# A double-banked recurrence step, expert sums on VectorE out of PSUM, and a causal attention without transposed probabilities

**Trace summary.** One profiled execution on the slowest core, in us unless ns is written; L12 is line 12 of the kernel. 1 busy time (PEld: TensorE's weight loads), 2 busy tenths in 40 slices (PEclk: granted clock), 3 DMA queues, 4 the chain that ended last, 5 costly groups with the idle time before them and its releaser, 6 DMA issues. The chain is left out here.

```text
span 4047.8 us, 44465 instructions
## 1 busy us (share of the span) xinstructions
PE 3422.7 (85%) x13910; PEld 2000.5 (49%) x13910; DVE 2407.1 (59%) x3708; ACT 1425.0 (35%) x2750; POOL 413.2 (10%) x364
## 2 busy tenths in 40 slices
PE   0698998998998987999968888767896979898887
PEld 0466666665666534555544445433343434455553
DVE  7699999999999885777743444521002002555552
ACT  0366666666666423343311111111001101444440
POOL 0110101101101132333300000000000000000000
PEclk9999999999999998999979999978998999666668
DMA  0121111111111124334201111001100010000001
GB/s 21 56 74 57 44 67 63 47 67 60 49 68 60 61 74 167 130 121 154 94 19 52 52 52 52 0 15 35 66 0 26 31 57 3 1 0 0 0 0 42
DMA packets 60448, 206.21 MB, mean 51 GB/s; under 512 B 7953, under 2 KB 8466, under 8 KB 47410
## 3 DMA queue, kind: packets, MB, share of 16 engines
q1 hardware_dynamic: 52562, 162.60, 10.7%
q10 hardware_dynamic: 7776, 42.47, 3.0%
HBM read 160.87 MB, written 44.17 MB: 51 GB/s over the span
## 5 line engine op out<-in xcount | busy, mean ns | idle before, releaser
L884 DVE TENSOR_TENSOR_SCAN S<-dt_arena 128x768 f32<-128x768 f32 x256 | 462.7, 1850 | 1.3 <-issue 1.3
L864 DVE TENSOR_TENSOR_SCAN dt_path<-dt_y,dt_floor 128x512 f32<-128x512 f32 x256 | 334.5, 1349 | 37.6 <-ACT dt_y L835 33.1
L825 PE MATMUL ps<-dt_dh,dt_xh 128*128 128x256 f32 x512 | 183.5, 358 | 91.6 <-DVE ps L875 91.6
L845 ACT ACTIVATE dt_arena<-ps 128x256 f32<-128x256 f32 x512 | 202.2, 524 | 125.0 <-PE ps L825 123.1
L1238 PE MATMUL ps<-gla_wo,gla_yT 128*128 128x512 f32 x544 | 239.0, 593 | 0.8 <-ACT gla_yT L1362 0.8
L647 PE MATMUL ps<-XT,dt_wq 128*128 128x512 f32 x512 | 238.2, 609 | 0.0
L656 PE MATMUL ps<-dt_wg,XT 128*128 128x512 f32 x512 | 230.1, 592 | 0.0
L815 PE MATMUL ps<-dt_dh,dt_xh 128*128 128x256 f32 x512 | 168.0, 328 | 23.9 <-POOL dt_dl L796 13.6
L875 DVE SCALAR_TENSOR_TENSOR ps<-dt_path 128x512 f32<-128x512 f32 x256 | 166.8, 697 | 35.5 <-ACT dt_arena L845 25.9
L2159 PE MATMUL ps<-ident,cau_ev 128*128 128x128 f32 x640 | 137.5, 366 | 57.8 <-DVE cau_ev L2203 55.9
L825 PEld LDWEIGHTS ps<-dt_dh,dt_xh 128*128 128x128 f32 x512 | 98.9, 193 | 144.8 <-DVE ps L875 125.4
(11 more groups left out here) (382 smaller groups left out, 6857.1 us busy)
## 6 DMA issues: line engine op xcount, KB each, us to landing
ahead_qk<-dt_ahead SPq DMA_DIRECT2D x80, 256.0 KB, 2.0
gla_qkT<-ahead_qk SPq DMA_DIRECT2D x16, 1280.0 KB, 6.1
ahead_gate<-dt_ahead SPq DMA_DIRECT2D x64, 256.0 KB, 2.2
gla_dec<-gla_g_dram SPq DMA_DIRECT2D x16, 1024.0 KB, 8.2
gla_sg<-ahead_gate SPq DMA_DIRECT2D x16, 1024.0 KB, 10.4
dt_we<-in_moe_w ACTq DMA_DIRECT2D x13, 1024.0 KB, 4.8
pair_w<-in_a_wqkv SPq DMA_DIRECT2D x8, 1536.0 KB, 6.5
dt_wq<-in_a_wq ACTq DMA_DIRECT2D x9, 1024.0 KB, 4.8
```

The lines of the kernel that those rows point to most:

```text
L825: last = pe.matmul(self.b_bank[:, c], a[:, c, x], b[:, j, c], start=False, stop=(c == C - 1 and n == 3), skip_group_check=True)
L845: last = act.activation(to[:, h].rearrange("p (c i) -> p c i", c=C), rest[:, h, :, :, n], ACT.Copy, scale=-1.0)
L864: last = dve.tensor_tensor_scan(self.path[:, h, 1:], self.y[:, h, :], self.floor[:, 0:1].to_broadcast([P, D]), 0.0, ALU.subtract, ALU.subt ...
L884: dve.tensor_tensor_scan(self.track[:, h, :], self.first[:, p % 2, h], self.second[:, p % 2, h], 0.0, ALU.add, ALU.subtract)
```

**Starting point.**

| what | before |
|---|---|
| median time | 4049.17 us |
| profiled execution, its own time | 4049.61 us |
| its span | 4047.8 us |
| PE busy | 3422.7 us, 85% |
| DVE busy | 2407.1 us, 59% |
| ACT busy | 1425.0 us, 35% |
| POOL busy | 413.2 us, 10% |
| exponentials of the causal attention, first to last start | 3452.2 to 3959.5 us |
| its transposes on PE, first to last start | 3453.8 to 3962.3 us |

**Computes.**

```python
# layer 0: linear attention with step sizes dt, and a mixture of 8 experts (two per token)
dt = softplus(hidden @ Win.T + dt_bias); g = dt * -exp(A_log_bias)
out = einsum('bsh,eho,bse->bso', x, expert_w, w_e)
...
# layer 3: causal attention, 32 heads of 16, 2 sequences of 512 tokens
scores = einsum('bqhd,bkhd->bhqk', xq, xk) * scale
scores = where(causal, scores, -1e30)
probs = softmax(scores)
out = einsum('bhqk,bkhd->bqhd', probs, xv).reshape(B, T, C) @ wo.T
```

**Patch.** In the recurrence the steps alternate between two pairs of PSUM banks and are written by one instruction for both heads, with the sign turned in ScalarE's copies; the projections use two banks in turn instead of four. Beside the softplus, VectorE multiplies each expert product out of PSUM by its routing weight and adds it to G, one after every fifth elementwise instruction. Causal attention first computes all scores of a group only for their maximum, puts the negated maximum as a further row beside the queries, computes the scores again with keys on the partitions, takes the exponential, and multiplies by the values with a column of ones for the sum; the division comes last. The output product has 4 blocks instead of 8, after transposes of its input, and its weights are loaded earlier.

```diff
+    EVERY = 5
+
+    def __init__(self, eng, tmp, beside):
+        self.eng, self.tmp, self.beside, self.n = eng, tmp, beside, 0
+
+    def settle(self):
+
+        self.eng.drain()
+        self.n += 1
+        if self.n % self.EVERY == 0:
+            next(self.beside, None)
...
-        pe.wait_ge(self.copied, i * self.n + u + 1)
-        bank = k.ps[:, s, :]
+        pe.wait_ge(self.copied, i * self.n + u + 1 + self.SLOTS - self.BANKS)
+        bank = k.ps[:, u % self.BANKS, :]
...
+    def later_weights(self, k, act, i, j):
+
+        act.wait_ge(self.projected, KV0 * self.n + (2 * i + j + 1) * self.LATER)
+        self.later_load(k, act, 2 * i + j + 2, j)
...
-    def later_add(self, k, pool, i, j, e, t):
-
-        n = (2 * i + j) * self.LATER + e
-        pool.wait_ge(self.copied, KV0 * self.n + n + 1 + self.SLOTS)
-        pool.tensor_tensor(k.G[:, t, :], k.G[:, t, :], self.out[:, e, 0, :], ALU.add).then_inc(self.summed, 1)
+    def later_sums(self, k, dve):
+
+        for x in range(KV0):
+            for e in range(self.LATER):
+                t = TT - self.LATER + e
+                dve.wait_ge(self.projected, KV0 * self.n + x * self.LATER + e + 1)
+                dve.scalar_tensor_tensor(k.G[:, t, :], k.ps[:, e, :], k.route[:, t, x:x + 1], k.G[:, t, :], ALU.mult, ALU.add).then_inc(self.summed, 1)
+                yield
...
-        self.b_bank = k.ps[:, 6:8, :].rearrange("p b (c h q) -> p (b c) h q", c=2, h=2)
+        self.b_bank = [k.ps[:, b:b + 2, :].rearrange("p b (c h q) -> p (b c) h q", c=2, h=2) for b in (6, 2)]
...
-        rest = self.b_bank.rearrange("p c h (i n) -> p h c i n", n=2)
+        rest = self.b_bank[p % 2].rearrange("p c h (i n) -> p h c i n", n=2)
...
-        for h in range(2):
-            after, before = (self.path[:, h, n:n + D].rearrange("p (c q) -> p c q", c=C) for n in (1, 0))
-            last = dve.scalar_tensor_tensor(self.b_bank[:, :, h, :], after, -1.0, before, ALU.mult, ALU.subtract)
-        last.then_inc(self.step_ready, 1)
+        after, before = (self.path[:, :, n:n + D].rearrange("p h (c q) -> p c h q", c=C) for n in (1, 0))
+        dve.tensor_tensor(self.b_bank[p % 2], after, before, ALU.add).then_inc(self.step_ready, 1)
...
-        dve.wait_ge(self.rest_copied, m + 2)
+        dve.wait_ge(self.rest_copied, m + 3)
...
-                do = Elementwise(dve, [t[:] for t in tmp])
+                do = Elementwise(dve, [t[:] for t in tmp], ahead.later_sums(k, dve))
...
+                    sp.dma_start(wo[:], k.ins["a3_wo"]).then_inc(wo_in, 16)
...
+                                               k.ps[:, 6 + half, :].rearrange("p (a q) -> p a q", a=4), ACT.Copy, scale=by).then_inc(copied, 1)
...
+            HP = 32
+            G = HB * NB
+            SLOTS = 4
+            SCORES, SMALL, SUMS = 4, 6, 7
+            CHUNKS = ((0,), (1,), (2, 3))
...
+                    def best(g, qt):
+                        i, b = where(g)
+                        n = 2 * (TB * g + TB - 1 - qt)
+                        q = slice(b * L + qt * P, b * L + (qt + 1) * P)
+                        for a in range(4):
+                            rows = slice(HP * a, HP * (a + 1))
+                            if n and a % 2 == 0:
+                                pe.wait_ge(best_used, n + a // 2 - 1)
+                            pe.matmul(k.ps[:, a, 0:(qt + 1) * P], QT[rows, i, q], KT[rows, i, b * L:b * L + (qt + 1) * P], start=True, stop=True)
+                        for a in range(4):
+                            last = pe.matmul(k.ps[:, a, qt * P:(qt + 1) * P], identb[:], maskb[:], start=False, stop=True, skip_group_check=True)
+                            if a % 2:
+                                last.then_inc(best_ps, 1)
...
+                    def scores(g, s):
+                        (i, b), (c, hp), n = where(g), divmod(s, 2), 6 * g + s
+                        if s == 0:
+                            pe.wait_ge(q_ready, g + 1)
+                        if n:
+                            pe.wait_ge(e_done, n)
+                        at = 0
+                        for kb in CHUNKS[c]:
+                            N = L - kb * P
+                            for h in range(2):
+                                rows = slice(HP * (2 * hp + h), HP * (2 * hp + h + 1))
+                                pe.matmul(k.ps[:, SCORES + h, at:at + N], KT[rows, i, b * L + kb * P:b * L + (kb + 1) * P],
+                                          qa[rows, g % 2, kb * P:L], start=(at == 0), stop=True, skip_group_check=True)
+                            at += N
+                        at = 0
+                        for kb in CHUNKS[c]:
+                            for h in range(2):
+                                last = pe.matmul(k.ps[:, SCORES + h, at:at + P], maskb[:], identb[:], start=False, stop=True, skip_group_check=True)
+                            at += L - kb * P
                         last.then_inc(sc_ps, 1)
...
+                    def weigh(g, c):
+                        n = 6 * g + 2 * c
+                        if c == 0:
+                            pe.wait_ge(staged, g + 1)
+                            if g:
+                                pe.wait_ge(o_copied, g)
+                        pe.wait_ge(e_done, n + 2)
+                        at = 0
+                        for kb in CHUNKS[c]:
+                            N = L - kb * P
+                            for a in range(4):
+                                last = pe.matmul(k.ps[HP * a:HP * (a + 1), SUMS, kb * P:L], vs[:, g % 2, kb, a, :],
+                                                 ev[:, (n + a // 2) % SLOTS, a % 2, at:at + N],
+                                                 start=(kb == 0), stop=(kb == TB - 1), skip_group_check=True)
+                            at += N
                         last.then_inc(pv_ps, 1)
...
+                    for qt in reversed(range(TB)):
+                        best(0, qt)
+                    turn_top(0)
+                    for g in range(G):
+                        more = g + 1 < G
+                        scores(g, 0)
+                        if more:
+                            best(g + 1, 3)
+                        scores(g, 1)
+                        if more:
+                            best(g + 1, 2)
+                        scores(g, 2)
+                        weigh(g, 0)
+                        scores(g, 3)
+                        if more:
+                            best(g + 1, 1)
+                        scores(g, 4)
+                        if more:
+                            best(g + 1, 0)
+                        scores(g, 5)
+                        weigh(g, 1)
+                        if g:
+                            turn_o(g - 1)
+                        if more:
+                            turn_top(g + 1)
+                        weigh(g, 2)
+                    turn_o(G - 1)
...
+                    def best(g, qt):
+                        n = 2 * (TB * g + TB - 1 - qt)
+                        for h in range(2):
+                            dve.wait_ge(best_ps, n + h + 1)
+                            dve.tensor_reduce(top[:, g % 2, qt, 2 * h:2 * h + 2, HD3], k.ps[:, 2 * h:2 * h + 2, 0:(qt + 1) * P], AX.X, ALU.max,
+                                              negate=True).then_inc(best_used, 1)
...
+                        dve.tensor_tensor(qa[:, g % 2, :], QT[:, i, b * L:(b + 1) * L], k.ps[:, SMALL, :], ALU.add).then_inc(small_used, 1)
...
+                        dve.reciprocal(r[:, g % 2], sums[:, :, :, HD3])
                         dve.drain()
-                        for h in range(2):
-                            e = ev[:, u % 2, h, 0:(UNITS[u][1] + 1) * P]
-                            last = dve.tensor_scalar(e, e, den[:, u % 8, h:h + 1], None, ALU.mult)
-                        last.then_inc(p_ready, 1)
-
-                    with dve.Fori(0, HB) as i:
-                        for u, (b, qt, hp) in enumerate(UNITS):
-                            if u >= 1:
-                                divide(u - 1, i * NU + u - 1)
-                            dve.wait_ge(sc_ps, i * NU + u + 1)
-                            bank = 2 * (u % 2)
-                            dve.tensor_reduce(nm[:, u % 2], k.ps[:, bank:bank + 2, 0:(qt + 1) * P], AX.X, ALU.max, negate=True)
-                            dve.drain()
-                            dve.tensor_scalar(nm[:, u % 2], nm[:, u % 2], scale, None, ALU.mult).then_inc(nm_ready, 1)
-                            if u >= 1:
-                                copy_p(u - 1, i * NU + u - 1)
-                        divide(NU - 1, i * NU + NU - 1)
-                        copy_p(NU - 1, i * NU + NU - 1)
+                        dve.tensor_tensor(O[:, b * TB:(b + 1) * TB, i * 4 * HD3:(i + 1) * 4 * HD3].rearrange("p t (a j) -> p t a j", a=4),
+                                          sums[:, :, :, 0:HD3], r[:, g % 2].unsqueeze(3).to_broadcast([P, TB, 4, HD3]),
```

(103 more changed lines are left out.)

138 lines of the change are left out of this document (55 added, 83 removed).

**Effect.** Run time went down by 5.8%.

The changed kernel takes 3812.32 us (median of 4 runs, 3802.41 to 3818.79) against 4047.51 us before (4 runs). The ratio is 0.9415, with a 95% interval from 0.939 to 0.9441. The profiled execution took 3818.79 us, its span is 3817.0 us, 230.8 us less than the span before.

| stretch | before, us | after, us | difference |
|---|---|---|---|
| span's start to the transposes behind the recurrence | 1384.5 | 1371.0 | -13.5 |
| from there to the memsets behind the softplus | 122.4 | 124.2 | +1.8 |
| from there to the last copy of turned keys and queries in layer 3 | 1936.7 | 1935.9 | -0.8 |
| from there to the first output product of layer 3 | 531.4 | 339.9 | -191.5 |
| from there to the first instruction behind the layer | 59.4 | 33.0 | -26.4 |

What follows compares the result with a forecast made beforehand. The prediction took VectorE as the longest engine in the recurrence and TensorE as the path in causal attention. Its terms, 33 + 3 + 83 + 34 = 153 us off, gave 3896 us, range 3785 to 4020 us.

Steps and rivals of the forecast that it cites:

- the causal attention would be bound by TensorE: Layer 3's causal attention: TensorE is the path; 40 transposes per group of four heads go, but scores are computed twice.
- the term that was mis-sized: Causal attention of layer 3: 27 us per new group against 32 us, 428 us in all, 83 us off.
- the step that the clock decides between gain and loss: Causal attention: a new group takes 37.5 us at the low clock, about 19 at twice it; the old took 32 us.
- the clock would come out higher with fewer waits: Causal attention: the new order has fewer waits, so the clock was put between 0.50 and 1.00, at 27 us per group.
- The low-clock price: New attention group at the low clock: 25 us scores, 10.5 value products, 2 for eight transposes, 37.5 us.
- The value products, set at 10.5 us per group: Causal attention: value products priced by columns like the score products at the low clock, 10.5 us per group.
- The recurrence was forecast 33 us shorter: Layer 0's recurrence: a second pair of banks and one instruction replacing two take 33 us off; scans' waits for ScalarE stay.
- the second pair of banks removes the wait of this write: Layer 0's recurrence: step writes into PSUM waited 35.5 us for copies; a second pair of banks removes most of it.
- The softplus was forecast 3 us shorter: Softplus behind layer 0's recurrence: the sums beside it stay paced by TensorE products, 3 us off.
- The output product was forecast 34 us shorter: Layer 3's output product: halved contraction saves 27 us, earlier weights some 7 us more, 34 us off.
- The way to slower: Clock low through all narrow products, 89 us more, nothing won in the recurrence: about 4104 us; chance of slower 0.06.

**Why the prediction was right in direction and too small.**

The main cause of the 235 us is the scores stage of causal attention: 531.4 us before, 339.9 after. TensorE is the busy engine in it, and its work got shorter: the value products take 54.1 us of its time instead of 159.7, and the transposes 24.2 instead of 137.5; against that the scores, now computed twice, take 190.7 instead of 156.0. A group, four heads of one sequence, took 32 us on the mean before. It now takes 26.2 us at a granted clock of 0.50 and 17.5 us at 1.00. By an estimate from these, 16 groups at 0.50 throughout would make 419 us, 92 less than the 511 before; the higher clock, 0.83 on the mean, brought them to 317.

Two properties of the new order were tested by taking them away. With the products in 128-column pieces the stage took 318.4 us with neighbouring products in different strips of the array (32 of its rows or columns), and 517.1 us with the same pieces head by head. With the products for the next maximum no longer between the score products, the stage took 608.4 us, at a granted clock of 0.50 instead of 0.83. Either loss alone takes nearly all of the gain or more, so the 199 and the 269 us are not to be added: the clock is part of both, and in the second run four heads' products for the maximum also no longer ran at once. What the missing transposes gave was not tested by itself.

- The forecast said that the causal attention would be bound by TensorE: right, it is busy for 295.7 of 317 us. It put a group at 37.5 us at the low clock and 19 at the full one, took 27 between them (428 us in the sum), and so 83 us off. This is the term that was mis-sized: the mean was 19.8 us per group, the price 26.2 at the low clock and 17.5 at the full one. With it fails the step that the clock decides between gain and loss: at either clock a new group is shorter than the 32 us of an old one. That the clock would come out higher with fewer waits was right, 0.83 against 0.67; that the fewer waits are the cause is not shown.
- The low-clock price was wrong because the value products and the products for the maximum were priced by columns at what two heads' score products cost. In the changed kernel four heads' products for the maximum take 2.09 us at the low clock, as long as two heads' score products (2.08 us). The value products, set at 10.5 us per group, took about 5 (1.94 + 1.51 + 1.51).
- The Trainium skill, in "TensorE: Matmul & The Clock Gate", Part 3 on packing small matmuls, says that products in different 32-row or 32-column tiles run concurrently, and gives 3.07 times for four row tiles. The trace agrees in kind: in pieces of 128 columns, four heads' products took 2.82 us head by head and 1.17 us in turn, 2.4 times. The forecast did not use it.
- The recurrence was forecast 33 us shorter and became 13.5 us shorter. In it VectorE writes the steps of a path into PSUM. That the second pair of banks removes the wait of this write was right: with one pair put back, and the projections in four banks again, it waited 44.4 us instead of 11.8. The step of the forecast that failed was to count the removed wait in full: the next scans took 21 us of it back, as they wait for ScalarE's copies, and the single instruction took 164.7 us where the two took 166.8. With the old banks the recurrence took 1382.3 us instead of 1371.0.
- The softplus was forecast 3 us shorter and became 1.8 us longer: a mis-sized small term. That TensorE's products pace it was right: TensorE is busy for 113 of the 124 us, and VectorE waits 13.0 us for the products that it adds up. With the sums put back on ScalarE and GpSimd its tensor_tensor instructions averaged 592 ns instead of 425, and the stretch still took only 121.4 us instead of 124.2.
- The Trainium skill, in "SBUF — State Buffer", "SBUF: two separate sides", says that VectorE and GpSimd share a pair of ports that one of them holds for a whole instruction. The 592 against 425 ns agree with it; that the port is the cause was not isolated here.
- The output product was forecast 34 us shorter, 27 by its halved sum and 7 by the earlier load of its weights. Both came out: from its first product on it was 26.4 us shorter, and the 8.4 us that TensorE waited for the weights before are gone. These 8.4 us are part of the 191.5 us of the stage before it.
- The way to slower, a clock that stays low throughout at 37.5 us per group, did not come about in the changed kernel. In the run with the moved products the clock stayed at 0.50 and a group took 37.6 us, the whole kernel 4087.78 us; that the price is the same is luck, as it has waits in it that the forecast did not count.

The sum of 153 us came out at 235 because the term of the attention was far too small, while that of the recurrence was too large.

What stays open: which work lets the clock fall and rise. In the changed kernel the clock stood at 0.50 for the 26 us from 3614 us on, with TensorE busy for 25.48 of them, and at 1.00 in the 18 us from 3571 us on, with 16.80 busy. The order of the work in them is the same. In the run with the sums put back, whose attention is the same, the clock was 0.50 at other places, in the first two groups and from 3719 to 3760 us, near the end.

**What to carry to other kernels.**

Where heads or experts give products that use only 32 rows or 32 columns, put products of different strips next to each other, and price them by the strips that run together; in the kernel before, with two heads' value products in turn, that shortened the stage by only 16 us. Fill a wait of TensorE with other products even if it is only about 1 us long: here an order with 96 us more of such waits also came with 172 us more of TensorE's time, by a lower clock and by fewer strips at once. A wait that a second buffer removes is counted only after looking at what the waiting engine meets next.

**What the runs showed of the hardware.**

- Long products over 512 columns were no cheaper than pieces of 128: a group took 17.5 us in one form and 17.7 us in the other, both at a granted clock of 1.00.
- A busy TensorE can lose its clock: with the pieces head by head the granted clock went from 1.00 to 0.50 between 3737 and 3750 us, with TensorE busy for 13.00 of the 13 us, and was 0.75 over the stage.
- With the products for the maximum moved, waits of at most 1.2 us, eight in a group of 37.6 us, went with a clock of 0.50 over all of the stage but some 3 us near its start.
- At a granted clock of 0.50 a group took 26.2 us against 17.5 at 1.00, 1.5 times and not twice as long.
- VectorE's tensor_tensor instructions of the softplus averaged 592 ns in the stretch with GpSimd's sums and 425 in the one without.
